# A vision-transformer tower on eight cores: token groups of 8, 8, 8, 4 and 4 pairs instead of four of 8, with scan batches sized by the group's width

## The chip, the cores and the metric

The kernel runs on all 8 cores of one Trainium2 chip. The time is the device time of the slowest core in microseconds. Each core owns 8 of the 64 images (rows); the cores don't exchange anything. Per core the engines are TensorE (PE, with its weight loads shown apart as PEld), VectorE (DVE), ScalarE (ACT), GpSimd (POOL) and SyncE (SP, which issues the loads). Each engine works through its own instructions in program order.

## What is computed

64 images are cut into 64 patches of 768 values. Every patch position n has its own Wq, Wk, Wv, and attention runs over the batch at each position:

```python
q, k, v = (einsum('bnf,nfd->bnd', flat, W) + b for W, b in ((Wq, bq), (Wk, bk), (Wv, bv)))
scores = einsum('bnd,cnd->nbc', q, k) / sqrt(192)
attn = einsum('nbc,cnd->bnd', softmax(scores), v)
att = layernorm(attn) * ln_g + ln_b + flat @ p1_w + p1_b
proj = mlp5(att) + att @ p2_w + p2_b          # five linear layers, folded into one matrix
h = concat([cls_tok, softmax(proj)], axis=1)  # 65 tokens of 192
h = h + ssm(layernorm(h))                     # a scan over the 65 tokens, state 192 x 16
h = h + int8_ffn(layernorm(h))
```

The scan is `state = exp(-delta * lambda) * state + delta * B` from token to token, and its output is read by C and multiplied by Wout (3072 x 192).

## The kernel before

**Staging.** A prologue folds the five linear layers into one 768 x 192 and one 192 x 192 matrix (to about 71 us). Then 32 pairs of patch positions are streamed: SP loads, for each pair, 2.3 MB of K and Q weights and 1.2 MB of V weights into a ring of three slots, and for every two pairs 0.8 MB of inputs. For each pair PE computes K and Q (`kq`, three parts of 24 matmul instructions), transposes them (`turn`, L470), computes the scores (`score`, L481), turns the probabilities (`place`, L489), and computes V (`values`, L458, three parts) one turn later. Turn n of the schedule holds K and Q of pair n and V of pair n-1.

**Groups.** Pairs are collected into groups (class `Group`, L50): group 0 is the class token alone (8 rows, M = 8), groups 1 to 4 hold 8 pairs each, that is 16 tokens times 8 images = 128 rows (M = 128). For a group, `own` (L499) adds the rows' own inputs times the folded matrix, 7 matmuls (14 instructions) of 192 columns; `mix` (L513) multiplies probabilities and values, one quadrant of 32 rows for two pairs, and its last quadrant waits for the copy of the last pair's values (`copy_v`, L680, on ACT).

**Hooks.** What follows for a group is a list of hooks (`group_hooks`, L82): center (DVE: attention divided by its sum, layer norm), transposes, project, soften (DVE and ACT: softmax, layer norm), step bias and step size (PE), split and stack (ACT and DVE: delta as three bf16 parts, copied side by side), then the scan in batches, quantise, the int8 product, finish and store. Per scan batch PE spreads delta over the states (`spread_steps`, L574), DVE makes the scan's input (L913), ACT the decays (L737, one exponential for each tile), DVE scans (L921) and reads the states (L929), PE multiplies by Wout (`output`, L593). 24 tiles of M columns are scanned; a batch fills a PSUM bank of 512 columns. Batches are of 4 tiles for every group, with half a batch first and last: 7 batches.

**Order.** `schedule()` (L98) writes one order by hand for all engines. After each of a turn's six parts one hook of the groups that wait is popped (L116, L131), first in, first out. A group's hooks are put in the queue at the end of turn last+1 (L130). After turn 32 the hooks that are left come in order, and then those of the last group (L133). Group 3's hooks (29) are popped from turn 24 to turn 29, and all of group 4's stand after the last mix. `own` stands in the first part of the turn of the group's second last pair, that is in turns 6, 14, 22 and 30.

**Narrow groups.** Where M is 64 or less, the output product is spread over several column blocks of the array (L601), and the partial sums are copied by DVE (`join_parts`, L933) and added by one more matmul (L608). Only the class group was narrow.

Of the kernel before, what the change touches and what calls it, by code (L numbers as in the profile page):

```python
# [20 lines left out]
OWN = NB // NCORES  # L21
# [7 lines left out]
NT = D // CT  # L29
# [5 lines left out]
BANK = 512  # L35
# [4 lines left out]
SR = ROWS_E + OWN  # L40


GROUP_PAIRS = (8, 8, 8, 8)
CLASS_AT = 4
SCAN_LAG = 2
SCAN_TILES = BANK // (max(GROUP_PAIRS) * 2 * OWN)
assert sum(GROUP_PAIRS) == NPAIR and max(GROUP_PAIRS) * 2 * OWN <= 128 and not any(n % 2 for n in GROUP_PAIRS)


class Group:  # L50


    def __init__(self, index, first_pair, pairs, first_token, batches_before):
        self.g, self.p0, self.np, self.t0 = index, first_pair, pairs, first_token
        self.last = first_pair + pairs - 1
        self.T = 2 * pairs if pairs else 1
        self.M = self.T * OWN
        starts = [0, *range(SCAN_TILES // 2, NT, SCAN_TILES), NT]
        self.batches = list(zip(starts, starts[1:]))
        self.nb = len(self.batches)  # L60
        self.b0 = batches_before

        self.shares = 128 // (QUAD if self.M <= QUAD else 2 * QUAD if self.M <= 2 * QUAD else 128)
        self.narrow = self.shares > 1


def make_groups():
    groups, pair, token, batches = [], 0, 0, 0
    for i, pairs in enumerate((0,) + GROUP_PAIRS):
        g = Group(i, pair, pairs, token, batches)  # L70
# [11 lines left out]
def group_hooks(g):  # L82

    wait = [[]]
    hooks = []
    if g.np:
        hooks += [["center"]] + 2 * wait + [["xhat_turn"], ["project", "soften", "step_bias"]] + 2 * wait
    else:
        hooks += [["soften", "step_bias"]] + wait
    hooks += [["token_turn"], ["step_size", "split"]] + wait + [["stack"]]  # L90
    for i in range(g.nb + SCAN_LAG + 2):
        step = [("spread", i), ("scan", i - SCAN_LAG), ("decay", i), ("read", i - SCAN_LAG), ("output", i - SCAN_LAG - 2)]
        hooks.append([(name, j) for name, j in step if 0 <= j < g.nb])
    hooks += [["quantise"]] + 3 * wait + [["quant_turn"], ["ffn", "finish"], ["store"]]
    return [[(s if isinstance(s, tuple) else (s, 0)) + (g,) for s in hook] for hook in hooks]


def schedule():  # L98

    order, waiting = [("fold", 0, None)], []  # L100
    ends = {g.last: g for g in GROUPS if g.np}
    for n in range(NPAIR + 1):
        if n == CLASS_AT:
            waiting += group_hooks(GROUPS[0])
        for part in range(3):
            if n < NPAIR:
                order.append(("kq", part, n))
            if part == 0 and n + 1 in ends:
                order.append(("own", 0, ends[n + 1]))
            if part == 1 and n:  # L110
                order.append(("place", 0, n - 1))
            if part == 2 and n - 1 in ends:
                order.append(("mix", 0, ends[n - 1]))
            if part == 2 and n < NPAIR:
                order.append(("copy_kq", 0, n))
            if waiting and n < NPAIR:  # L116
                order += waiting.pop(0)
        for part in range(3):
            if n:
                order.append(("v", part, n - 1))  # L120
            if part == 0 and n < NPAIR:
                order.append(("turn", 0, n))
            if part == 2 and n:
                order.append(("copy_v", 0, n - 1))
            if part == 1 and n < NPAIR:
                order.append(("score", 0, n))
            if part == 2 and n - 1 in ends:
                order.append(("mix", 1, ends[n - 1]))
                if n < NPAIR:
                    waiting += group_hooks(ends[n - 1])  # L130
            if waiting and n < NPAIR:  # L131
                order += waiting.pop(0)
    for hook in waiting + group_hooks(GROUPS[-1]):  # L133
        order += hook
    return order


ORDER = schedule()

NARROW = {g.g: sum(o.narrow for o in GROUPS[:g.g + 1]) for g in GROUPS}  # L140
# [13 lines left out]
def vit_tower(nc, a, out):  # L154
    with ExitStack() as ctx:
        def sb(name, shape, dt=F32):
            return ctx.enter_context(nc.sbuf_tensor(name, shape, dt))
# [45 lines left out]
        kq_sb = sb("kq_sb", [128, D + DH])  # L203
        v_sb = sb("v_sb", [128, max(GROUP_PAIRS), D + 1])
        kT_sb = sb("kT_sb", [DH, 2, 2, NB])
        qT_sb = sb("qT_sb", [DH, 2, 2, OWN])
        smax = sb("smax", [SR, 2])
        prob = sb("prob", [SR, NB])
        probT = sb("probT", [128, max(GROUP_PAIRS), QUAD])
        attn = sb("attn", [128, D])  # L210
# [905 lines left out]
```

## Time and profile before

| | us |
|---|---|
| median of 3 runs | 480.12 |
| runs | 479.6, 480.12, 483.71 |
| profiled execution, slowest core (2), first to last instruction | 480.2 |
| spans of the eight cores in it | 473.2 to 480.2 |
| PE busy | 419.2 (87%) |
| DVE busy | 144.9 (30%) |
| ACT busy | 104.1 (22%) |
| loaded from memory | 138.12 MB |

The record gives no other time for the profiled execution than its span. PE's busy share is high, but matmuls overlap and their ends are modelled, so it has to be read by stages: what PE waits for in each, and which engine has the last work at the end.

### The profile page before, as it was taken

Reading aid. Unit: us, or ns where it says so; the run is one execution under the profiler, and the core shown is the slowest. Engines: PE = TensorE matmul, PEld = TensorE weight load, DVE = VectorE, ACT = ScalarE, POOL = GpSimd, SP = SyncE. Lnnn points to the kernel's source line nnn. Section 1 sums busy time; section 2 is a strip of 40 time slices with the busy share of each in tenths; the row PEclk is TensorE's granted clock in tenths of the full one; section 3 lists DMA queues with packets and bytes.
Section 4 is the critical chain, followed back from the end, with each engine's and each line's share of the span. In section 5 each row is a group of like instructions: output and inputs, shape, how many; then the busy total and the mean of one; then the engine's idle time right before and its main releaser. Section 6 shows DMA issues by size and latency. Waiting matters only on the chain.

```text
span 480.2 us, 10852 instructions; the slowest of 8 cores (473.2 to 480.2 us)
## 1 busy us (share of the span) xinstructions
PE 419.2 (87%) x4506; PEld 261.9 (55%) x4506; DVE 144.9 (30%) x387; ACT 104.1 (22%) x348; POOL 32.2 (7%) x88
## 2 busy tenths in 40 slices
PE   0699999989996979999968999999697999996483
PEld 0699974545543445765533557655253576654472
DVE  3000010112320124932001259321022593112395
ACT  1011111113310115501100154011011640111450
POOL 0000000010010020100000201100002011000101
PEclk9988899998999989999997899999898999998568
DMA  7999879999999999999999999999999999960000
GB/s 206 270 310 335 300 240 313 335 337 334 336 341 326 336 337 342 333 336 336 330 325 345 338 324 335 344 337 326 337 335 330 346 325 339 335 227 2 1 0 10
DMA packets 25030, 139.22 MB, mean 290 GB/s; under 512 B 2883, under 2 KB 5718, under 8 KB 16406
## 3 DMA queue, kind: packets, MB, share of 16 engines
q1 hardware_dynamic: 24390, 138.13, 86.9%
q8 instruction: 37, 0.61, 0.5%
q10 hardware_dynamic: 592, 0.40, 0.3%
q14 instruction: 11, 0.09, 0.1%
HBM read 138.12 MB, written 0.40 MB: 288 GB/s over the span
## 4 chain that ended last, share of the span: by engine, by line
PE 59%; DMA 25%; SPq 5%; DVE 4%; ACT 3%; issue 2%; POOL 0%; POOLq 0%; ACTq 0%; DVEq 0%
DMA ring<-in_wkq 23%; PE ps_kq L380 22%; PE ps_w L380 15%; PE ps_v L380 8%; PE ps_o L380 7%; PE ps_mix L380 3%; DMA bffn_bc<-in_bffn 3%; PE ps_att L380 2%; SPq L368 2%; ACT d_stack L727 2%; PE ps_att L476 2%; DVE work L929 1%; SPq L351 1%; DVE work L921 1%; SPq L339 1%
## 5 line engine op out<-in xcount | busy, mean ns | idle before, releaser
L380 PE MATMUL ps_kq<-ring,xring 128*8 128x96 f32 (+1 forms) x2304 | 158.6, 293 | 22.8 <-DMA ring<-in_wkq 22.7
L380 PEld LDWEIGHTS ps_kq<-ring,xring 128*8 128x8 f32 (+1 forms) x2304 | 63.5, 105 | 111.7 <-issue 109.4
L380 PE MATMUL ps_v<-ring,xring 128*64 128x192 f32 x768 | 84.3, 342 | 0.0
L833 DVE TENSOR_TENSOR kT_sb<-ps_att,p 96x256 f32<-96x256 f32 x32 | 13.4, 420 | 170.4 <-PE ps_att L476 170.4
L380 PEld LDWEIGHTS ps_v<-ring,xring 128*64 128x64 f32 x768 | 47.5, 138 | 20.5 <-issue 13.1
L380 PE MATMUL ps_o<-wout,work 128*128 128x192 f32 (+1 forms) x240 | 44.5, 351 | 2.1 <-DVE work L929 2.1
L737 ACT ACTIVATE work<-ps_w,neglam 128x128 f32<-128x128 f32 (+1 forms) x120 | 32.4, 348 | 34.9 <-DVE work L913 34.8
L380 PEld LDWEIGHTS ps_o<-wout,work 128*128 128x128 f32 (+1 forms) x240 | 34.0, 180 | 5.6 <-DVE work L929 3.5
L921 DVE TENSOR_TENSOR_SCAN work<-work 128x544 f32<-128x544 f32 (+3 forms) x35 | 33.1, 947 | 0.0
L380 PE MATMUL ps_w<-ring 128*128 128x192 f32 x72 | 15.8, 392 | 15.0 <-DMA ring<-in_w3t 11.1
L929 DVE TENSOR_TENSOR work<-work,bc_rep 128x512 f32<-128x512 f32 (+3 forms) x35 | 28.0, 800 | 0.3
L700 ACT ACTIVATE probT<-ps_att 128x16 f32<-128x16 f32 x32 | 5.9, 186 | 101.3 <-PE ps_att L380 101.3
L1021 POOL COPY xown<-xring 128x96 f32<-128x96 f32 x32 | 11.5, 390 | 227.9 <-DMA xring<-in_x 158.0
L689 ACT ACTIVATE prob<-ps_att,smax 40x64 f32<-40x64 f32 x32 | 9.9, 309 | 75.7 <-DVE smax L844 75.2
L678 ACT ACTIVATE kq_sb<-ps_kq 128x288 f32<-128x288 f32 x32 | 13.2, 413 | 48.3 <-PE ps_kq L380 48.3
L380 PEld LDWEIGHTS ps_w<-ring 128*128 128x128 f32 x72 | 15.2, 237 | 15.3 <-issue 15.3
L913 DVE TENSOR_TENSOR work<-ps_w,bc_rep 128x512 f32<-128x512 f32 (+3 forms) x35 | 18.0, 515 | 16.3 <-PE ps_w L380 16.3
L380 PE MATMUL ps_w<-d_stack,stack_spread 96*128 96x128 bf16 (+1 forms) x120 | 12.7, 227 | 6.6 <-ACT d_stack L727 5.6
L476 PE MATMUL ps_att<-ident,kq_sb 128*96 128x128 f32 x96 | 17.0, 286 | 0.5 <-ACT kq_sb L678 0.5
L1006 POOL TENSOR_TENSOR ve<-mv,eps 128x1 f32<-128x1 f32 (+1 forms) x14 | 2.6, 189 | 212.9 <-DVE mv L783 212.9
L380 PE MATMUL ps_w<-work 128*128 128x192 f32 x72 | 14.5, 373 | 0.0
L380 PEld LDWEIGHTS ps_w<-work 128*128 128x128 f32 x72 | 14.1, 222 | 0.4 <-issue 0.4
(127 smaller groups left out, 321.9 us busy)
## 6 DMA issues: line engine op xcount, KB each, us to landing
ring<-in_wkq SPq DMA_DIRECT2D x64, 1152.0 KB, 27.4
ring<-in_wv SPq DMA_DIRECT2D x64, 576.0 KB, 27.0
xring<-in_x SPq DMA_DIRECT2D x16, 768.0 KB, 27.5
ring<-in_w3t SPq DMA_DIRECT2D x2, 1152.0 KB, 12.1
work<-in_w2t SPq DMA_DIRECT2D x1, 2304.0 KB, 19.0
wout<-in_w1t SPq DMA_DIRECT2D x1, 2304.0 KB, 25.2
wout<-in_wout SPq DMA_DIRECT2D x1, 2304.0 KB, 11.2
ring<-in_w SPq DMA_DIRECT2D x1, 576.0 KB, 4.7
```

Of the source, the lines that this page charges most:

```text
L368: sp.dma_start(ring[:, at + i * PIECE // 2:at + (i + 1) * PIECE // 2], a["wv"][n - 1, i]).then_inc(v_loaded[(n - 1) % RING][i], 16)
L380: return nc.tensor.matmul(o, l, r, start=start, stop=stop, skip_group_check=True)
L476: last = nc.tensor.transpose(ps_att[0:DH, i * 128:(i + 1) * 128], kq_sb[:, i * DH:(i + 1) * DH], ident[:, :])
L678: fn(kq_sb[:, :], ps_kq[:, 0:D + DH], ACT.Copy).wait_op(kq_done, n + 1, "sem-ge").then_inc(kq_copied, 1)
L689: fn(prob[:, :], ps_att[0:SR, SCORE], ACT.Exp, scale=ATT_SCALE, bias=smax[:, 1:2]).wait_op(score_bias, n + 1, "sem-ge").then_inc(weighed, 1)
L727: last = fn(d_stack[QUAD * part:QUAD * (part + 1), third * 2 * g.M:(third + 1) * 2 * g.M], d_part[QUAD * third:QUAD * (third + 1), part, c ...
L737: last = fn(segments(a_buf, g, j, j + 1)[:, :, 1:], ps_w[i % 3][:, (j - j0) * g.M:(j - j0 + 1) * g.M].rearrange("p (b t) -> p b t", t=g.T) ...
L833: v.tensor_tensor(kT_sb[:, :, :, :].rearrange("p h e c -> p (h e) c"), ps_att[0:DH, 0:256].rearrange("p (i c) -> p i c", c=NB), bk[:, n, : ...
L913: v.tensor_tensor(in_tiles(segments(db_buf, g, j0, j1)[:, :, 1:]), rep, b, ALU.mult).wait_op(rep_ps, g.b0 + i + 1, "sem-ge").then_inc(inpu ...
L921: v.tensor_tensor_scan(h_buf[:, j0 * w:j1 * w], a_buf[:, j0 * w:j1 * w], db_buf[:, j0 * w:j1 * w], 0.0, ALU.mult, ALU.add).wait_op(decay_r ...
L929: v.tensor_tensor(y_buf[:, j0 * g.M:j1 * g.M].rearrange("p (j t b) -> p j b t", t=g.T, b=OWN), in_tiles(segments(h_buf, g, j0, j1)[:, :, 1 ...
L1021: p.tensor_copy(xown[:, g.g % 2, :, 2 * OWN * j:2 * OWN * (j + 1)].rearrange("p k (e b) -> p k e b", e=2), xring[:, n % (2 * XRING), :, :, ...
```

## The change

The 32 pairs are cut into five groups of 8, 8, 8, 4 and 4 pairs, so the last two have 64 rows. The number of tiles in a scan batch follows each group's width: 4 tiles at 128 rows (7 batches, as before), 8 tiles at 64 rows (4 batches of 4, 8, 8 and 4 tiles), and all 24 tiles in one batch for the class group. `own` moves from the first part of turn last-1 to the third part of turn last+1, ahead of the first part of `mix`; for the last group that is turn 32. Through `g.narrow` groups 4 and 5 take the path of partial outputs and their join.

```diff
-GROUP_PAIRS = (8, 8, 8, 8)
+GROUP_PAIRS = (8, 8, 8, 4, 4)
...
-SCAN_TILES = BANK // (max(GROUP_PAIRS) * 2 * OWN)
...
-        starts = [0, *range(SCAN_TILES // 2, NT, SCAN_TILES), NT]
+        tiles = BANK // self.M
+        starts = [0, *range(tiles // 2, NT, tiles), NT]
...
             if n < NPAIR:
                 order.append(("kq", part, n))
-            if part == 0 and n + 1 in ends:
-                order.append(("own", 0, ends[n + 1]))
             if part == 1 and n:
                 order.append(("place", 0, n - 1))
             if part == 2 and n - 1 in ends:
+                order.append(("own", 0, ends[n - 1]))
                 order.append(("mix", 0, ends[n - 1]))
```

## Rows read from the trace of the kernel before

**Rows 1.** The page, its first line.

```profile
span 480.2 us, 10852 instructions; the slowest of 8 cores (473.2 to 480.2 us)
```

**Rows 2.** Windows: length, busy us (x) of PE, PEld, DVE, ACT, POOL; PEclk, DMA, GB/s.

```profile
300.00:350.00 50.00, 45.85 (x579) 25.52 (x573) 8.89 (x28) 5.81 (x19) 2.25 (x7) 0.97 1.00 337
...
415.30:425.50 10.20, 10.20 (x127) 6.31 (x125) 0.88 (x4) 1.16 (x5) 0.00 (x0) 1.00 0.96 335
425.50:437.70 12.20, 12.16 (x159) 6.56 (x155) 0.88 (x4) 2.30 (x8) 0.00 (x0) 1.00 0.21 84
...
454.50:471.80 17.30, 14.10 (x67) 11.95 (x68) 16.75 (x21) 6.97 (x24) 0.00 (x0) 0.68 0.00 1
```

**Rows 3.** Waits of PE, 330 to 440 us: us in total, times, longest.

```profile
PE ps_kq L380 <- DMA ring<-in_wkq: 7.7, 3, 4.2
```

**Rows 4.** Timeline, PE, start of pair 26: start, us, instructions [idle before <- releaser].

```profile
366.10 2.26 PE L380 MATMUL ps_kq<-ring,xring 128*64 128x192 f32 x24 [3.13 <-DMA ring<-in_wkq]
```

**Rows 5.** Chain of waits, pairs 30 and 31: start, us, what.

```profile
416.81 2.47 PE ps_mix L380 x14
...
428.83 1.52 PE ps_kq L380 x24
430.34 0.80 PE ps_v L380 x8
...
433.86 0.80 PE ps_mix L380 x12
...
436.76 0.96 PE ps_mix L380 x4
```

**Rows 6.** Timeline, all engines, end of turn 28.

```profile
405.67 0.34 DVE L947 TENSOR_TENSOR h<-ps_o,resid 128x192 f32<-128x192 f32 x1
...
406.25 0.87 PE L380 MATMUL ps_v<-ring,xring 128*64 128x192 f32 x8
...
409.64 0.31 ACT L684 ACTIVATE v_sb<-ps_v 128x192 f32<-128x192 f32 x1
```

**Rows 7.** Chain of waits, group 2's hooks on PE: projection, bias rows, step sizes.

```profile
268.62 0.65 PE ps_mix L380 x4
269.27 0.60 PE ps_w L380 x4
...
275.26 3.88 PE ps_w L380 x16
```

**Rows 8.** Chain of waits, the last group's hooks.

```profile
442.57 0.37 DVE z_stat L865
...
446.26 0.68 PE ps_w L533 x2
...
454.57 0.39 PE ps_w L380 x2
...
472.92 0.37 DVE h L947
...
477.85 0.36 DVE o_sb L962
```

**Rows 9.** Timeline: class group's step sizes, group 3's stacking copies and a spread.

```profile
111.21 0.77 PE L380 MATMUL ps_w<-xsT,p 96*96 96x8 f32 x8
...
376.92 2.54 ACT L727 ACTIVATE d_stack<-d_part 32x256 bf16<-32x256 bf16 x6
...
380.61 0.40 PE L380 MATMUL ps_w<-d_stack,stack_spread 96*128 96x128 bf16 x4
```

**Rows 10.** Groups by shape, 100 to 140 and 434 to 481 us: busy us, mean ns.

```profile
L737 ACT ACTIVATE work<-ps_w,neglam 128x8 f32<-128x8 f32 x24 | 4.6, 269 | 6.4 <-DVE work L913 6.3
...
L921 DVE TENSOR_TENSOR_SCAN work<-work 128x544 f32<-128x544 f32 x5 | 6.4, 1276 | 0.0
L929 DVE TENSOR_TENSOR work<-work,bc_rep 128x512 f32<-128x512 f32 x5 | 5.4, 1085 | 0.0
```

## The prediction

> **What bounds the kernel now.** I read the page first, then the windows by stage, then PE's waits, and last the timeline and the chain of waits from 366 us on. The profiled execution spans 480.2 us [rows 1]; that is 0.1 us from the median of the runs shown, so what lies around the span counts as nothing here. Three stages matter. Up to about 366 us the kernel is bound by its loads: the 16 DMA engines are busy all the time while PE works 45.85 of 50 us [rows 2], and what PE waits for is the next K and Q weights. Between 330 and 440 us there are three such waits, 7.7 us together [rows 3]; the last ends at 366.10 [rows 4]. From 366 us on, PE never waits for a load again. It is behind: the windows of pairs 30 and 31 show it busy throughout, while DMA moves its last bytes at the start of the second one [rows 2]. Work added to PE after pair 26 therefore delays everything behind it. The third stage starts at 437.72, when the last attention product ends (436.76 + 0.96) [rows 5]: the last group's chain of 42.5 us, mostly DVE, ACT and PE handing one small tile to the next, at 128 rows.
>
> **What the order becomes.** Six hooks are handed out per pair. Group 4 (pairs 24 to 27) gets its hooks at the end of pair 28's turn, when four hooks of group 3 are still waiting. Turns 29, 30 and 31 pop 18: those four and 14 of group 4's 26. So 12 hooks of group 4 (from the fourth spread to the store) are left over and stand in every engine's program ahead of all 26 of group 5. DVE works strictly in that order. It cannot start group 5's centering before group 4's finish. Before, nothing stood between the last attention product and the last group's centering.
>
> **PE before the last attention product.** The terms are added to 437.72.
>
> Turn 28: group 4's own rows cost the 14 matmul instructions of the old ones, 2.47 us [rows 5], as the moving side stays 192 columns. One quadrant of the mix moves here: a third of 0.80 us, 0.27. The last quadrant waits for the copy of pair 27's values. In ACT's order that copy is behind the exponentials of pair 28, and those wait for a DVE that does group 3's quantise first (its first step is at 405.67): the value product ends at 406.25 + 0.80, its copy at 409.95 [rows 6]. PE did not care; now it stands 2.9 us, and 0.55 more for the product. Sum 6.2 us. If the wait were covered it would be 3.3.
>
> Turn 29 has the same hooks as before, less group 4's centering on DVE, which nothing waits for in time: 0.
>
> Turn 30 took 10.2 us [rows 2] with own rows (2.47) that are gone from it. It gains two pairs of transposes (0.68 at 128 rows and half clock [rows 8]; so 0.3 each), the projection (0.65) and the bias rows (0.60, so 0.35 at 64) [rows 7]: 1.6. DVE now has group 4's soften ahead of the bias adds of turn 30. From the end of the projection to the scaled tokens it takes 3.7 us (442.57 to 446.26) [rows 8], and the adds some 0.5 more, an estimate from DVE's steps of 0.37; PE has 2.4 us of other work (bias rows, two thirds of the values at 0.80, a turn), so it stands 1.8. Sum 1.6 + 1.8 - 2.5 = +0.9.
>
> Turns 31 and 32: the step sizes are 16 instructions, 3.88 us at 128 columns [rows 7]; eight of them at 8 columns took 0.77 [rows 9], so 64 columns lie between 1.6 and 3.88, and I take 2.2. Twenty spread matmuls at 64 columns, where four at 128 take 0.40 [rows 9], so 0.8 to 2.0: 1.3. The stacking copies took 2.54 us on ACT at 256 columns [rows 9], at 128 between 1.3 and 2.5, say 1.9; they follow the copy of K and Q (0.4), and PE has only 1.3 us of work meanwhile: it stands 1.1 before the first spread. Group 5's own rows come here, directly ahead of the last mix: 2.47. One quadrant instead of three: -0.53. Sum 6.5 us.
>
> So the last attention product ends at 437.7 + 6.2 + 0.9 + 6.5 = 451.3. The loads end about 428 (0.21 of 12.2 us of DMA time are left at 425.5 [rows 2]) and cover none of this.
>
> **Clock.** After the wait of 3.13 us, pair 26's first third took 2.26 us instead of 1.52 [rows 4, 5]; its second third was slow too, so a dip costs some 1.5 us. Group 3's own rows move into turn 24 and fill about 2.0 us of that wait; the same dip may then not occur, and another may occur behind the new stand of 2.9 us in turn 28. I take 0, with 1.5 either way. The Trainium skill (TensorE: Matmul & The Clock Gate, HAM oscillation — how this bites in real kernels) lays such dips to gaps in which the array waits for data and advises keeping gaps short. By that rule the sum would be 1.5 lower for the shorter gap in turn 26 and 1.5 higher for the longer one in turn 28, so the same.
>
> **Group 4's rest.** From there DVE and PE must do: fourth spread and a half-width input (0.35 + 0.4), a read (1.09), a scan of 576 columns (1.28 at 544, 1.2 net of the overlap), a read (1.09), then a half-width scan and read (0.7 + 0.6) [rows 10]: 5.4. The last four output tiles add 1.0: four products of 192 columns on half the array took 0.80 at full clock [rows 5], so 1.6 at half. At 64 rows the group counts as narrow, so its output is in two parts that DVE copies (about the 0.37 us of the add at 472.92) and PE joins in a product (0.3 warm to 0.7): 1.1 with hand-offs. Then from h1's add to finish: 472.92 to 478.21, 5.3 us [rows 8]. Sum 12.8; group 5's centering starts at 464.1.
>
> **Group 5.** From the last attention product to the first spread it took 437.72 to 454.57, 16.85 us [rows 5, 8]. Most steps have 192 columns, whatever the rows, and keep their time. Step sizes save some 0.8, the stacking copies 0.6, seven other steps on 256 columns about 0.1 each: 14.7, bounded by 13 and 16.85. The scan stage had DVE busy 16.75 us for 24 tiles of 128 columns [rows 2]; half the columns cost at least 8.4, and four batches of seven 9.6: 9.0, and 0.4 for the first spread. Output tiles and join: 2.2. From h1's add to the end: 7.3, as before. Sum 33.6.
>
> 464.1 + 33.6 = 497.7, or **498 us**, 3.7% slower. The half-wide tail saves 2.2 + 8; it costs 13.6 ahead of it, 12.8 of group 4 that now stand in the tail, and 1.1 for the join.
>
> Elsewhere the change costs nothing that I can find: the class group's seven scan batches become one (24 matmuls and 24 exponentials as before, 4.6 us on ACT [rows 10], in one block), and the other own rows move two turns later; both lie where DMA is busy all the time [rows 2]. The later own rows free their buffer later, for which POOL's copies of the group after next wait, but those stand four turns behind at least (pair 28 against turn 24). SP gets one more bias load of under 50 KB with a wait for group 3's centering, which ends turn 24, before SP comes to turn 28; queued behind it are weights for turn 29. DVE's copy of the output parts waits for the store of the group before, issued over 20 us earlier for group 4 and in an empty queue for group 5.
>
> **Rivals.**
> A. The added PE work is absorbed. It needs PE to wait for loads in pairs 28 to 31. For it: DMA is busy till about 428 us, so PE is only 6 to 9 us behind. Against: no wait for a load after 366.10. If all but the own rows and one product vanished, 13.6 would become 2: 485.7, slower by 1.2%.
> B. The tail is simply half as wide. Its place is DVE's queue after the last attention product: if group 4's rest were done by then, the tail would be 42.5 - 2.2 - 8.0 + 1.1 = 33.4, and with the own rows' 2.5 on the path the end is 473.6. It decides where group 5's centering starts: within 1 us of the last mix, or after group 4's finish. Against it: 12 hooks stand between.
> C. The class group in one block. Its 24 exponentials stand on ACT ahead of pair 5's copy of K and Q; if that stall of some 3 of the 4.6 us were not covered by the loads, the stream would be late by so much: 501. Against: DMA busy at 100% around it, with three pairs of weights in the ring.
> D. The stands on PE (2.9, 1.8, 1.1) don't occur because DVE and ACT are earlier than I think: 491.
>
> **How the numbers follow.** Forecast 0.66, D 0.13, A 0.10, C 0.06, B 0.04, and 0.01 for no difference by mishap. My own unknowns (steps 2, spreads 1, clock 1.5, join and scan 2) give the forecast 492 to 504; D, and A down to its better half, reach to 487: range 487 to 505. Within 1% (475.3 to 484.9), about what a measurement can tell from no change, lies only the lower end of A: 0.05. Faster by over 1% is B: 0.04. Slower 0.91.
>
> **What would show it.** Right: no new wait for loads before 366 us; the last group's mix ending near 451; between it and the centering (reciprocal) about 13 us with group 4's scans, quantise and finish; four scan batches after the last spread in some 9 us; a PE wait for the copied values near 410. Wrong: a centering right after the last mix, DMA waits on PE in pairs 28 to 31, or a last mix before 442.

## The result, and the profile after

The change makes the kernel slower: 502.02 us (median of 4 executions, 500.86 to 504.34) against 479.86 for the kernel before on the same chip, ratio 1.048, 95% interval 1.043 to 1.052. The forecast was 498 us, with a range of 487 to 505.

The profiled execution took 501.34 us, of which 499.0 lie between its first and last instruction (the page's first line; before [rows 1]):

```profile
span 499.0 us, 11189 instructions; the slowest of 8 cores (486.9 to 499.0 us)
```

The windows by stage of the kernel after follow, on its slowest core: length, busy us (and instructions) of PE, PEld, DVE, ACT and POOL, then PEclk, DMA share and GB/s. They are turns 28, 29 and 30, turns 31 and 32, group 4's rest, group 5 up to its first spread, its scan stage, outputs with the join, and the end.

```profile
391.17:409.55 18.38, 15.95 (x154) 9.66 (x154) 6.49 (x16) 1.12 (x5) 1.29 (x3) 1.00 1.00 334
409.55:422.19 12.64, 12.64 (x117) 5.79 (x118) 1.40 (x6) 1.13 (x4) 0.00 (x0) 0.59 0.75 265
422.19:433.48 11.29, 9.73 (x126) 5.19 (x121) 4.08 (x14) 2.29 (x9) 3.48 (x9) 1.00 0.33 115
433.48:452.12 18.64, 17.48 (x201) 11.07 (x200) 6.93 (x18) 9.10 (x38) 0.00 (x0) 1.00 0.01 1
452.12:464.39 12.27, 6.12 (x59) 3.86 (x58) 7.77 (x16) 1.20 (x5) 1.28 (x3) 0.90 0.01 1
464.39:479.26 14.87, 6.51 (x29) 5.02 (x29) 5.30 (x20) 3.95 (x14) 2.95 (x7) 0.50 0.01 3
479.26:488.95 9.69, 6.62 (x54) 4.68 (x56) 8.91 (x12) 5.12 (x24) 0.00 (x0) 0.50 0.00 0
488.95:491.91 2.96, 2.36 (x22) 1.42 (x20) 0.36 (x3) 0.00 (x0) 0.00 (x0) 0.94 0.00 0
491.91:499.00 7.09, 0.68 (x4) 0.30 (x4) 2.61 (x8) 0.27 (x1) 1.28 (x3) 0.80 0.03 8
```

The same turns of the kernel before, 28, 29, 30, and 31 with 32 (two of them stood in [rows 2], cut a little otherwise):

```profile
395.25:406.95 11.70, 11.70 (x132) 7.33 (x133) 4.86 (x10) 0.65 (x3) 0.19 (x1) 1.00 0.99 335
406.95:415.27 8.32, 8.32 (x119) 4.40 (x115) 2.93 (x11) 1.65 (x6) 1.58 (x4) 1.00 1.01 332
415.27:425.55 10.28, 10.28 (x129) 6.37 (x125) 0.88 (x4) 1.24 (x5) 0.00 (x0) 1.00 0.97 338
425.55:437.72 12.17, 12.12 (x159) 6.53 (x153) 0.88 (x4) 2.25 (x8) 0.00 (x0) 1.00 0.20 82
```

Subtracting line by line: turn 28 is 6.7 us longer, turn 29 4.3, turn 30 1.0, the last two 6.5, together 18.5. Turn 28 began 4.1 earlier (391.17 against 395.25), so the last attention product ends 14.4 later, at 452.12 instead of 437.72. Then come 12.3 us that did not exist, and from there to the end 34.6 us instead of 42.5. The sum is 14.4 + 12.3 - 7.9 = 18.8, the difference of the two spans. The medians differ by more, 22.2: the profiled execution of before was a long one. In every execution of that kernel whose cores are on record, 1.5 to 1.7 us lie outside the span of the slowest core, so its 480.2 make about 481.8 by this estimate, 1.9 above the median.

The 4.1 us are between two cores of two executions. Over all eight cores turn 28 began at 387.9 to 395.6 before and at 381.2 to 391.2 after, with medians of 391.1 and 389.4; by these, the kernels differ by some 1.8 us. From the start of turn 28 to the end of the last mix it takes 42.5 us on every core before, and 56.7 to 61.0 after.

The start of turn 28 goes back to pair 26. In the timeline of PE it no longer waits for its weights there, and the first third is at full speed; [rows 4] had 3.13 us of wait and a first third of 2.26 us. (The dip is not gone, it comes later in the pair; see the part on the clock below.)

```profile
362.39 1.53 PE L379 MATMUL ps_kq<-ring,xring 128*64 128x192 f32 x24
...
409.11 0.51 PE L379 MATMUL ps_mix<-v_sb,probT 128*32 128x193 f32 x2 [2.43 <-ACT v_sb L683]
409.55 4.29 PE L379 MATMUL ps_kq<-ring,xring 128*64 128x192 f32 x48
...
422.19 3.05 PE L379 MATMUL ps_kq<-ring,xring 128*64 128x192 f32 x48
...
432.11 0.40 PE L379 MATMUL ps_att<-kT_sb,qT_sb 96*8 96x64 f32 x8 [1.56 <-DVE qT_sb L835]
...
442.78 0.28 PE L379 MATMUL ps_w<-d_stack,stack_spread 96*128 96x64 bf16 x4 [1.16 <-ACT d_stack L726]
```

The three new stands (idle time of PE while it waits for an operand) are in brackets: 2.43 us before the last quadrant of group 4's mix, 1.56 for the K and Q of turn 30, and 1.16 for the stacked step sizes. Behind the first, 48 instructions that take 3.05 us in turn 30 take 4.29; the window of turn 29 has a granted clock of 0.59. Such a stretch at the lower of the clock's two levels is called a dip below.

In the chain of waits, the last mix and the centering of group 5 are no neighbours any more. Between them stands group 4, from a spread (452.12) to its finish, for 12.3 us:

```profile
451.18 0.94 PE ps_mix L379 x4
452.12 0.23 PE ps_w L379 x4
...
464.39 0.16 DVE rsum L852
...
485.48 5.35 PE ps_o L379 x40
490.86 0.37 DVE o_sb L936
...
491.91 0.36 DVE h L946
```

### The profile page after: what moved, and what is told of

It is laid out like the page before. It is cut to its first block, busy times and chain, and to the rows that moved or that the text cites. A ratio compares the mean times of both kernels' runs of the same rounds, so it can differ in the third digit from the quotient of the medians.

```text
span 499.0 us, 11189 instructions; the slowest of 8 cores (486.9 to 499.0 us)
## 1 busy us (share of the span) xinstructions
PE 430.4 (86%) x4628; PEld 262.9 (53%) x4628; DVE 152.1 (30%) x401; ACT 108.6 (22%) x387; POOL 33.4 (7%) x98
## 4 chain that ended last, share of the span: by engine, by line
PE 59%; DMA 23%; SPq 7%; DVE 5%; issue 2%; ACT 2%; POOL 1%; POOLq 0%; ACTq 0%; DVEq 0%
DMA ring<-in_wkq 21%; PE ps_kq L379 20%; PE ps_w L379 15%; PE ps_v L379 8%; PE ps_o L379 8%; PE ps_mix L379 4%; DMA bffn_bc<-in_bffn 2%; SPq L350 2%; PE ps_att L379 2%; SPq L367 2%; PE ps_att L475 2%; SPq L361 1%; ACT d_stack L726 1%; SPq L338 1%; DVE work L928 1%
## 5 line engine op out<-in xcount | busy, mean ns | idle before, releaser
L379 PE MATMUL ps_kq<-ring,xring 128*8 128x96 f32 (+1 forms) x2304 | 163.8, 299 | 19.6 <-DMA ring<-in_wkq 19.4
L379 PEld LDWEIGHTS ps_v<-ring,xring 128*64 128x64 f32 x768 | 48.3, 141 | 22.2 <-issue 14.2
L379 PE MATMUL ps_o<-wout,work 128*128 128x192 f32 (+2 forms) x288 | 42.2, 356 | 3.8 <-DVE work L928 3.8
L736 ACT ACTIVATE work<-ps_w,neglam 128x128 f32<-128x128 f32 (+2 forms) x144 | 35.3, 361 | 25.7 <-DVE work L912 25.2
L379 PEld LDWEIGHTS ps_o<-wout,work 128*128 128x128 f32 (+2 forms) x288 | 31.9, 165 | 9.5 <-DVE work L928 5.3
L920 DVE TENSOR_TENSOR_SCAN work<-work 128x544 f32<-128x544 f32 (+4 forms) x30 | 32.7, 1090 | 4.3 <-ACT work L736 4.3
L379 PE MATMUL ps_w<-ring 128*128 128x192 f32 x72 | 15.6, 388 | 14.7 <-DMA ring<-in_w3t 11.3
L928 DVE TENSOR_TENSOR work<-work,bc_rep 128x512 f32<-128x512 f32 (+2 forms) x30 | 27.3, 910 | 0.4
L379 PEld LDWEIGHTS ps_w<-ring 128*128 128x128 f32 x72 | 15.1, 235 | 14.9 <-issue 14.9
L912 DVE TENSOR_TENSOR work<-ps_w,bc_rep 128x512 f32<-128x512 f32 (+2 forms) x30 | 17.4, 580 | 12.2 <-PE ps_w L379 12.1
L379 PE MATMUL ps_w<-d_stack,stack_spread 96*128 96x128 bf16 (+2 forms) x144 | 11.3, 210 | 5.4 <-ACT d_stack L726 4.1
L475 PEld LDWEIGHTS ps_att<-ident,kq_sb 128*96 128x96 f32 x96 | 9.3, 129 | 10.8 <-issue 6.5
L379 PE MATMUL ps_att<-kT_sb,qT_sb 96*8 96x64 f32 x256 | 12.7, 220 | 2.3 <-DVE qT_sb L835 2.2
```

Of the source, the lines that this page charges most:

```text
L379: return nc.tensor.matmul(o, l, r, start=start, stop=stop, skip_group_check=True)
L475: last = nc.tensor.transpose(ps_att[0:DH, i * 128:(i + 1) * 128], kq_sb[:, i * DH:(i + 1) * DH], ident[:, :])
L736: last = fn(segments(a_buf, g, j, j + 1)[:, :, 1:], ps_w[i % 3][:, (j - j0) * g.M:(j - j0 + 1) * g.M].rearrange("p (b t) -> p b t", t=g.T) ...
L912: v.tensor_tensor(in_tiles(segments(db_buf, g, j0, j1)[:, :, 1:]), rep, b, ALU.mult).wait_op(rep_ps, g.b0 + i + 1, "sem-ge").then_inc(inpu ...
L920: v.tensor_tensor_scan(h_buf[:, j0 * w:j1 * w], a_buf[:, j0 * w:j1 * w], db_buf[:, j0 * w:j1 * w], 0.0, ALU.mult, ALU.add).wait_op(decay_r ...
L928: v.tensor_tensor(y_buf[:, j0 * g.M:j1 * g.M].rearrange("p (j t b) -> p j b t", t=g.T, b=OWN), in_tiles(segments(h_buf, g, j0, j1)[:, :, 1 ...
```

## The experiments

All edits are to the kernel after. Ratios are to the kernel before on the same chip.

**1. Is it the cut into two groups, or the two other edits?**

```diff
-GROUP_PAIRS = (8, 8, 8, 4, 4)
+GROUP_PAIRS = (8, 8, 8, 8)
```

> The changed kernel with four groups of 8 pairs again; the batches by width (which here only change the class group) and the later own rows stay. My theory, that the loss comes from cutting the last eight pairs into two groups: within 1% of the kernel before, 478 to 484 us; own rows for the last group stand 2.5 us later, those of turn 30 are gone. Rival, that the class group in one block or the later own rows delay the stream: over 490 us, with PE waits or DMA gaps between 100 and 150 us.

Measured: 481.58 us, ratio 1.002 (0.998 to 1.006). The class group in one block and the later own rows cost nothing that can be measured; the loss comes with the cut. Turn 28 starts early here too, at 388.76 (median of the eight cores 389.3), so that gain comes with the two edits that stay, and most likely with the later own rows, which stand ahead of the wait that went. It is not kept, since PE then meets the loads again, and from 422.2 to 429.0 us its granted clock is 0.50 (waits on PE, 380 us to 445):

```profile
PE ps_kq L379 <- DMA ring<-in_wkq: 2.5, 2, 1.6
```

**2. Own rows into the stand of turn 28.** Group 4's own rows and the first part of its mix need nothing that is late, so they are put between the last value product and the last quadrant, where PE stood 2.43 us.

```diff
-            if part == 2 and n - 1 in ends:
+            if part == 2 and n - 1 in ends and ends[n - 1].g != 4:
                 order.append(("own", 0, ends[n - 1]))
                 order.append(("mix", 0, ends[n - 1]))
...
             if part == 2 and n - 1 in ends:
+                if ends[n - 1].g == 4:
+                    order.append(("own", 0, ends[n - 1]))
+                    order.append(("mix", 0, ends[n - 1]))
                 order.append(("mix", 1, ends[n - 1]))
```

> The changed kernel, with group 4's own rows and first mix moved behind the last value product of turn 28, where PE stands for ACT's copy of the values; the same instructions. Theory: the 2.4 us stand is filled, and the half clock of turn 29 (4.3 us more than before) does not occur: 495 to 500 us against 502. Rival, that the stand is covered by loads or by work that is late anyway: 501 to 503. If only the stand goes and the clock dips all the same: 499 to 500.

The first measurement gave 1.035 with an interval of 1.022 to 1.049, too wide to decide, so the same kernel was measured again in five rounds:

> The same kernel as in the run with own rows in the gap, to narrow its interval. Its trace showed turns 28 and 29 at 15.2 and 8.4 us against 18.4 and 12.6 of the changed kernel, 7.4 us less, and the tail unchanged. Theory: 493 to 497 us, a ratio of 1.025 to 1.035. Rival, that what is won in the stream is lost again behind it: 500 or more, 1.043 or more.

Measured: 497.45 us, ratio 1.036 (1.033 to 1.040). The stand is gone, and turn 28 and turn 29 are 3.2 and 4.3 us shorter than after; yet the total gains only 4.6 of these 7.4 (5.5 by the ratios), a little less than expected. The windows of its slowest core (turns 28, 29, 30, and 31 with 32) show why:

```profile
391.38:406.57 15.19, 15.19 (x154) 9.62 (x154) 6.53 (x16) 1.17 (x5) 1.29 (x3) 1.00 1.00 322
406.57:414.95 8.38, 8.38 (x117) 4.46 (x118) 1.40 (x6) 1.13 (x4) 0.00 (x0) 1.00 1.00 346
414.95:426.25 11.30, 9.74 (x127) 5.19 (x122) 4.08 (x14) 2.30 (x9) 3.48 (x9) 1.00 0.72 239
426.25:449.17 22.92, 22.79 (x199) 13.31 (x197) 6.84 (x18) 9.12 (x38) 0.00 (x0) 0.70 0.01 4
```

Now the last two turns are 4.3 us longer than after (22.92 against 18.64), at a clock of 0.70, right behind the stand of 1.56 us in turn 30 (timeline of PE):

```profile
424.87 0.40 PE L382 MATMUL ps_att<-kT_sb,qT_sb 96*8 96x64 f32 x8 [1.56 <-DVE qT_sb L838]
```

The seven other cores took 24.0 us from group 4's projection to the last mix, this one 28.3. One dip left, and the slowest of eight cores carried it.

**3. No stand at all.** The kernel of experiment 2, with group 4's projection in a hook of its own. Each later step of group 4 then comes one slot later, when its inputs are ready.

```diff
-        hooks += [["center"]] + 2 * wait + [["xhat_turn"], ["project", "soften", "step_bias"]] + 2 * wait
+        front = [["project"], ["soften", "step_bias"]] if g.g == 4 else [["project", "soften", "step_bias"]]
+        hooks += [["center"]] + 2 * wait + [["xhat_turn"]] + front + 2 * wait
```

> The kernel with group 4's own pairs placed before mix 1 of turn 28, and with group 4's next two steps split (the projection in a hook of its own, then the softmax with the step bias), so that every later hook of group 4 comes one slot later and its inputs are ready when TensorE reaches them. Theory (the core that sets the time is one whose clock dipped after TensorE stood 1.56 us in turn 30 for the rotated k and q of group 4): without that stand and the 1.16 us one for d_stack no core dips, the cores lie within 5 us of each other from the projection to the last mix, and the slowest takes 491 to 495 us, ratio 1.022 to 1.030. Rival (dips come without a stand, or the steps moved behind the last mix cost as much as is saved): 496 to 500 us, ratio 1.033 to 1.042.

Measured: 496.37 us, ratio 1.029 (1.025 to 1.034). The ratio is the theory's, though the end of its interval just touches the rival's 1.033; the time lies at the rival's edge, but the runs of before beside it were longer too, so the ratio decides. PE's waits from 390 us to the last mix are down to 0.3 and 0.2 us. The windows of its slowest core (turns 28, 29, 30, 31 with 32, group 4's rest) are at full clock up to the last mix:

```profile
395.97:411.17 15.20, 15.20 (x155) 9.64 (x154) 6.53 (x16) 1.16 (x5) 1.29 (x3) 1.00 1.02 340
411.17:419.54 8.37, 8.37 (x116) 4.45 (x117) 1.40 (x6) 1.12 (x4) 0.00 (x0) 1.00 0.96 310
419.54:428.72 9.18, 9.18 (x126) 5.28 (x121) 2.86 (x10) 1.86 (x7) 1.26 (x4) 1.00 0.65 226
428.72:446.64 17.92, 17.40 (x196) 10.89 (x192) 5.66 (x20) 7.76 (x31) 2.23 (x5) 1.00 0.01 5
446.64:461.31 14.67, 6.43 (x67) 4.10 (x66) 10.04 (x19) 2.94 (x13) 1.28 (x3) 0.90 0.01 1
```

From group 4's own rows (the first matmul on its inputs) to the start of the last quadrant of group 5's mix all eight cores take 37.6 to 37.8 us. What still parts the cores of the profiled execution is when the loads let them reach turn 28: this one came to group 4's own rows 6.9 us behind the fastest. The rest of group 4 grew by 2.4 us against after, as it has one step more left over. With that cost counted in, two fifths of the loss (1.048 to 1.029) were stands and the dips behind them.

**4. Group 5's centering ahead of group 4's rest.** Centering, transposes and projection of group 5 are interleaved with group 4's remaining hooks; group 5's transposes also wait for group 4's decays.

```diff
-    for hook in waiting + group_hooks(GROUPS[-1]):
+    hooks = group_hooks(GROUPS[-1])
+    center, xhat_turn, project = hooks[0], hooks[3], hooks[4][:1]
+    hooks[4] = hooks[4][1:]
+    left = waiting[:1] + [center] + waiting[1:3] + [xhat_turn] + waiting[3:4] + [project] + waiting[4:]
+    for hook in left + hooks[1:3] + hooks[4:]:
```

> The changed kernel, with group 5's centering, its transposes and its projection put between the hooks that are left of group 4 instead of behind them, and one wait of PE on ACT's decays for the bank that they share. Theory, that group 5 starts late only because every engine has group 4's rest first: the 4.9 us from centering to projection leave the end of the chain and about 1.5 us of DVE work come into group 4's rest: 497 to 499.5 us. Rival, that the tail is set by something that both groups share whatever the order (PE at half clock): 501 to 503.

Measured: 502.61 us, ratio 1.044 (1.035 to 1.054). The time is the rival's, but the interval is wide enough to hold both, so the trace decides: from the end of the last mix to the end it takes 46.8 us, after 46.9, where the theory wanted 3.4 less (4.9 less, 1.5 more). It fell. That PE's clock is the reason, as the rival had it, is not shown. The last mix ends at 454.10, and group 4's finish comes 16.8 us later (12.3 after), since the centering with its wait for POOL now stands in DVE's line ahead of it (chain of waits):

```profile
453.16 0.94 PE ps_mix L383 x4
...
455.84 0.42 DVE attn L858
...
457.19 0.55 POOL rstd L1012
...
460.57 2.83 PE ps_o L383 x16
...
470.56 0.36 DVE o_sb L966
```

**5. Group 4 done before the last mix.** Two hooks per slot from turn 29 on, so none of group 4 is left over.

```diff
-            if waiting and n < NPAIR:
-                order += waiting.pop(0)
+            for _ in range(2 if n > 28 else 1):
+                if waiting and n < NPAIR:
+                    order += waiting.pop(0)
```

> The changed kernel, with two hooks handed out in each slot from turn 29 on, so that all of group 4 is done ahead of turn 32 and none of it stands behind the last mix. Theory, that group 4's chain takes its some 33 us wherever it stands and only work of the stream can hide it: the last mix comes 5 to 10 us later than at 452, since PE now stands for DVE and ACT between its own parts, and the 12.3 us of the rest are gone: 493 to 500 us. Rival 1, that the rest in the tail was pure loss and the stream has room for it: 488 to 490. Rival 2, that the rest was hidden anyway: over 502.

Measured: 503.8 us, ratio 1.053 (1.048 to 1.057); the theory fell. The time lies where rival 2 put it, but not for its reason, as the rest was not hidden. The centering does follow the last mix at once, but that mix is 14.9 us later than after (chain):

```profile
466.06 0.96 PE ps_mix L381 x4
467.04 0.17 DVE rsum L854
```

Group 5's centering starts at 467.0, against 464.4 after: the 12.3 us of group 4 are paid ahead of the last mix instead of behind it. PE's waits from 400 us to the mix are now 2.4 us for the values, 2.4 for the scaled tokens, 2.2 for the stacked step sizes and 2.1 for the scan's reads, and its clock is at the lower level from 425 to 440 us (window):

```profile
425.00:440.00 15.00, 12.74 (x113) 7.15 (x114) 2.41 (x10) 4.76 (x17) 1.20 (x4) 0.50 0.15 61
```

How much of the 14.9 us is this dip, and how much the waits, was not parted.

**6. The same with own rows in the gap** (the edits of experiments 2 and 5 together).

> Both edits: own rows in the gap of turn 28, and two hooks a slot from turn 29 on. Theory: the gains add up, as the one ends with turn 29 and the other begins there: 7 us less than with two hooks alone, 486 to 493 us. Rival: once PE stands for group 4's chain, work saved ahead of it is waited out: no more than 2 us less than with two hooks alone.

Measured: 499.26 us, ratio 1.043 (1.038 to 1.047). It is 4.5 us better than experiment 5, between the two expectations, and 1.8 worse than experiment 2. The last mix ends at 460.48, the centering starts at 460.50.

**7. Other sizes: the last group comes with none of the group before it left.** The last two groups have 96 rows, so they take the plain output path, without column blocks and join.

```diff
-GROUP_PAIRS = (8, 8, 8, 4, 4)
+GROUP_PAIRS = (4, 8, 8, 6, 6)
```

> The changed kernel with groups of 4, 8, 8, 6 and 6 pairs. The group before the last ends with pair 25 instead of 27, so that all of its 28 hooks are handed out before turn 32; the last group has 96 rows and 6 batches. Theory, that the unfinished group ahead of the last one is what costs: no hooks between the last mix and the last centering, a tail of 37 to 39 us, 474 to 481 us. Rival, that a fifth group itself costs (own rows, output and hooks of one more group on PE): 488 us or more.

Measured: 481.59 us, ratio 1.002 (0.997 to 1.006), 0.6 us above the theory's band in time and far from the rival. The centering follows the last mix, and from there to the end (span 478.8) are 37.1 us instead of 42.5:

```profile
440.76 0.96 PE ps_mix L379 x4
441.74 0.17 DVE rsum L852
...
462.32 9.56 PE ps_o L379 x44
```

So a narrower last group does save 5.4 us once nothing stands between, but the last mix comes 4.0 us later than before, and the outputs of the tail are now one long block on PE, 9.56 us. A fifth group gives nothing even where none is left unfinished; with one left, it comes out 20 us worse (502.0), though the sizes differ too.

The later mix is mainly more work on PE. Two windows of the mix tile on PE, which holds own rows, mix and projection, run from the start of pair 26 to the end of the last mix, here and in the kernel before (length, PE busy us and instructions, PEclk, DMA, GB/s):

```profile
362.08:441.72 79.64, 9.42 (x56) 0.96 0.78 264
366.10:437.72 71.62, 4.43 (x30) 0.98 0.86 292
```

The stretch is 8.0 us longer and starts 4.0 us earlier. Of the 8.0, 5.0 are on this tile: with groups that end at pair 25, group 4's own rows, mix and projection stand in this stretch, where PE no longer waits much for loads, while in the kernel before group 3's stand ahead of it. The remaining 3.0 are mostly waits for loads (2.1 against none behind the start of pair 26) and more time at the lower clock.

**8. The same sizes, with group 4's quantise one slot later.**

```diff
-    hooks += [["quantise"]] + 3 * wait + [["quant_turn"], ["ffn", "finish"], ["store"]]
+    hooks += (wait if g.g == 4 else []) + [["quantise"]] + (2 if g.g == 4 else 3) * wait + [["quant_turn"], ["ffn", "finish"], ["store"]]
```

> Groups of 4, 8, 8, 6 and 6 pairs, with group 4's quantise handed out one slot later, behind the bias adds of turn 30 or 31 in DVE's order instead of ahead of them. In the run of these groups PE stood 4 us for those adds (output ends at 421.25, scores begin at 425.15). Theory: the stand shrinks to 1 us or less: 476 to 479.5 us, faster than the kernel before by up to 1%. Rival, that place and values behind it wait for the same DVE: 480 to 482 as before.

Measured: 482.71 us, ratio 1.007 (1.005 to 1.010), so the theory fell (the rival's 480 to 482 is just missed too). The 4 us that I had read from the chain of experiment 7 as a stand of PE were none. Its timeline there has one of 0.34 us:

```profile
425.15 0.40 PE L379 MATMUL ps_att<-kT_sb,qT_sb 96*8 96x64 f32 x8 [0.34 <-DVE qT_sb L835]
```

A chain names who released whom, not how long an engine had nothing to do.

**9. Batch sizes alone.** Batches of four tiles for every group, as before.

```diff
-        tiles = BANK // self.M
+        tiles = 4
```

> The changed kernel with batches of four tiles for every group, as before: seven batches of at most 256 columns for groups 4 and 5, seven for the class group. Theory: each step of 256 columns takes 0.58 to 0.63 of one of 512 (0.42 to 0.67, 0.62 to 1.09), so group 5's scan stage gets 1 to 3 us longer, group 4 has 15 hooks left instead of 12, of which the three more are part scans, and loses as much: 504 to 508 us against 502. Rival, that PE's output products bound the end of the scan stage and DVE's batches don't matter: 501 to 503.

Measured: 502.68 us, ratio 1.048 (1.041 to 1.055), in the rival's band. From the last mix to the addition behind the join it is 40.2 us (454.44 to 494.64), after 39.8 (452.12 to 491.91). The timeline of PE shows what takes the place of DVE's saving, at the end of group 5's scan stage:

```profile
483.23 0.69 PE L379 MATMUL ps_w<-d_stack,stack_spread 96*128 96x64 bf16 x10 [2.26 <-ACT d_stack L726]
...
488.65 4.90 PE L379 MATMUL ps_o<-wout,work 128*64 128x192 f32 x36
```

With small batches the outputs start sooner. From the first spread to the last output it takes 10.3 us (483.23 to 493.55), with wide batches 11.6 (479.26 to 490.83), where 40 of 48 output instructions are left at 485.48. The small batches lose 1.7 us ahead of that (28.8 from the last mix to the first spread, after 27.1), where group 4 has more of them left over. The two nearly cancel, so the batches do matter at each end, only not in the sum.

**10. No partial outputs and join at 64 rows.**

```diff
-        self.shares = 128 // (QUAD if self.M <= QUAD else 2 * QUAD if self.M <= 2 * QUAD else 128)
+        self.shares = 128 // (QUAD if self.M <= QUAD else 128)
```

> The changed kernel with groups 4 and 5 on the plain output path: all 24 products of a group add into the same 64 rows, and there is no copy and no join; the class group stays narrow. Theory, that two products run side by side on the narrow path: the last output tiles take up to twice as long (5.3 us for 20 tiles in the changed kernel, so up to 10), less 1.1 us of join for each group: 503 to 508 us. Rival, that the join is what costs and products are hidden behind the scans: 499.5 to 501.

Measured: 504.16 us, ratio 1.052 (1.042 to 1.061), in the expected band, though the interval overlaps that of the kernel after. The trace tells more than the time does: without column blocks the last outputs run 10.75 us,

```profile
484.60 10.75 PE ps_o L379 x48
```

or 0.22 us each, where after shows 5.35 for 40 instructions, 0.13 us each, and 1.05 for the copy and join (490.86 to 491.91).

## Why the prediction was right, and where not

**Mechanism and order: right.** Experiments 1, 5 and 7 show together that the cut costs time because group 4 is unfinished when the stream ends. No place was found in which its chain is free: behind the last mix it costs 12.3 us; ahead of it, it delays the mix by 14.9, a dip included.

Core 5 tests the sum ahead of the last mix without the clock, as its granted clock was 1.00 from turn 28 to the last mix:

```profile
388.90:445.59 56.69, 51.55 (x591) 30.38 (x591) 18.93 (x54) 13.71 (x54) 4.77 (x12) 1.00 0.58 202
```

That is 14.2 us more than the 42.5 of before, where the terms gave 13.6.

**The terms that held.** Turn 28 was to take 6.2 us more and took 6.7, with a stand of 2.43 (2.9 forecast) for the values of pair 27. Turn 30: 0.9 forecast, 1.0 found, with a stand of 1.56 (1.8). Turns 31 and 32: 6.5 and 6.5, with one of 1.16 (1.1). Group 4's rest: 12.8 and 12.3; up to the first spread 14.7 and 14.9; the scan stage 9.4 and 9.7. The end is 7.1 where 7.3 was forecast. Outputs and join were put at 2.2 and are 3.0.

Two terms inside these sums were wrong and cancelled. A quadrant of the mix was priced as a third of the 0.80 us that three take. In the timeline of PE one alone takes 0.77 (401.35 to 402.12, at full clock), as long as three side by side, so turn 28 has 0.5 more and turns 31 and 32 do not get their 0.53 back. Against that, the stand of turn 28 was 0.5 shorter than forecast, and the spreads took 0.9 instead of 1.3.

**The term that was mis-sized is the clock.** I took 0 with 1.5 either way. On the slowest core, the stand of turn 28 cost 4.3 us in turn 29, three times my bound. At pair 26 nothing was won from the clock: from the pair's first matmul to its transposes the two slowest cores take the same time at the same granted clock (before, after):

```profile
366.10:377.28 11.18, 11.18 (x103) 6.05 (x103) 1.84 (x5) 2.83 (x8) 0.00 (x0) 0.85 0.99 334
362.39:373.58 11.19, 11.19 (x106) 6.18 (x101) 2.75 (x8) 3.62 (x11) 2.46 (x7) 0.85 0.99 334
```

Before, the first third is slow (2.26 us); after, the last one is (2.62 at 369.82, against 1.59). What went is the wait ahead of the pair, which the sum had left in: PE's waits for loads from 330 us on fell from 7.7 [rows 3] to 4.3, and turn 28 starts 4.1 us earlier. (Ahead of pair 26 all eight cores waited before, 1.5 to 3.1 us; after, none does, and one waits 0.9 us within the pair.) The earlier start and the dip of turn 29 nearly cancel (+0.2), so the last mix came at 452.12 where 451.3 was forecast, for a reason that the sum did not have: that it came so close is luck. The Trainium skill (TensorE: Matmul & The Clock Gate, HAM oscillation — how this bites in real kernels) lays dips to gaps in which the array waits. The trace agrees behind the stand of turn 28, where 4.3 us came; on the slowest core it does not bear out the 1.5 that was to go at pair 26, as the wait went and the dip stayed. Over the eight cores it does in part: in 22 us around the pair (354 to 376) the granted clock after is 1.00 on three cores and 0.92 on five, while before (358 to 380) it is 0.69 to 0.92.

**Time around the span.** I took what lies outside the first and last instruction as nothing. In the profiled execution of after it is 501.34 - 499.0 = 2.3 us, and with the missed 1.3 of the span (499.0 against 497.7) that makes the 3.6 between forecast and execution. Such time lies outside the span of the kernel before as well (1.5 to 1.7 us); a sum that starts from a span gives a span.

**The rivals.** Rival D (no stands, 491) is no description of this kernel, but experiment 3 built it: without stands the ratio is 1.029, which on 479.86 is 494 us. Rival C (class group, 501) gives nearly the right time for a wrong reason; experiment 1 excludes it. Rival A (absorbed) falls with PE's waits: on the slowest core the last one for a load ends at 337.15, and no core has one in pairs 28 to 31. Rival B (a tail half as wide) has its condition met only in other kernels (experiments 5 to 7); where it was met for free, at 6 and 6 pairs, the gain was spent ahead of it.

**What stays open.** Why the dip comes where it does, and on which cores, was not resolved, nor how the cost of experiment 5 divides into waits and clock. At 4, 8, 8, 6, 6 pairs the cause that I tried was none; the windows lay the later mix mainly to more work on PE, but no run tested that. No order of two groups of 4 pairs was found that beats four groups of 8; the best is 2.9% slower.

## What to carry to other kernels

A smaller last piece shortens the tail only if the piece before it is finished when the stream ends: with in-order engines its remaining chain cost 12.3 us behind the stream and no less ahead of its end, so the cut should leave each piece as many slots as it has steps. Where TensorE stands for one late operand, put TensorE work there that needs nothing late, and look at all cores: the stand itself cost 2.4 us, the clock behind it up to 4.3 more, and the slowest core sets the time.

## What I had not expected of the hardware

One and the same stand does not cost every core the same. In the kernel after, all eight cores stood 2.42 to 2.43 us in turn 28. From group 4's own rows to its projection four cores then took 27.8 to 27.9 us, three 24.9 to 25.0 and one 23.6, with the same instructions. The windows of core 1 and of core 5 show the granted clock of that stretch:

```profile
399.31:427.15 27.84, 25.41 (x253) 12.70 (x252) 5.72 (x21) 2.75 (x10) 2.55 (x7) 0.82 0.84 288
...
397.04:420.61 23.57, 21.15 (x253) 11.36 (x252) 5.71 (x21) 2.77 (x10) 2.55 (x7) 1.00 0.98 340
```

The mean of 0.82 is a mix of the two levels, 2.4 GHz and 1.2 GHz. The stand of 1.56 us in turn 30 was followed by no dip on any core of the kernel after, by one on one core of eight in experiment 2, and on three in experiment 10. Without the stand of turn 28, in experiments 2 and 3 (where the own rows come later, so the stretch is shorter), it took 16.5 to 16.6 us on all eight cores. What decides which core dips, the runs don't show. The Trainium skill (TensorE: Matmul & The Clock Gate, What's actually happening) says that the clock's observation of the array runs freely and is not reset when a kernel starts, by which a core's luck would lie in where its stand falls; no run here shows that.
